# Input stage of an eight-core transformer kernel: engine order, epsilon adds and warm-up matmuls rearranged

**Profile.** One profiled execution on the slowest core, in us unless ns is written; L12 is line 12 of the kernel. 1 busy time (PEld: TensorE's weight loads), 2 busy tenths in 40 slices (PEclk: granted clock), 3 DMA queues, 4 the chain that ended last, 5 costly groups with the idle time before them and its releaser, 6 DMA issues. The chain is left out here.

```text
span 363.3 us, 6757 instructions; the slowest of 8 cores (361.6 to 363.3 us)
## 1 busy us (share of the span) xinstructions
PE 345.3 (95%) x2182; PEld 285.5 (79%) x2182; DVE 258.9 (71%) x638; ACT 226.4 (62%) x525; POOL 198.7 (55%) x206
## 2 busy tenths in 40 slices
PE   7998899999999989999999999999999887999997
PEld 7775678888888887778888888889798666787786
DVE  4788797778785854789787768565567955778635
ACT  2679775766685556577567658455732657787623
POOL 2424668777788235357777788916761313434500
PEclk9999999999999999999999999999999998999999
DMA  6100000000000020000000000006300000000000
GB/s 171 56 0 1 2 0 2 1 1 3 0 2 0 0 63 6 2 0 2 1 1 2 1 2 0 3 0 186 107 0 2 1 2 0 3 2 2 2 2 15
DMA packets 6987, 5.83 MB, mean 16 GB/s; under 512 B 1060, under 2 KB 6438, under 8 KB 6824
## 3 DMA queue, kind: packets, MB, share of 16 engines
q1 hardware_dynamic: 6948, 5.39, 5.4%
q10 hardware_dynamic: 4, 0.00, 0.0%
HBM read 5.26 MB, written 0.13 MB: 15 GB/s over the span
## 5 line engine op out<-in xcount | busy, mean ns | idle before, releaser
L1159 POOL TENSOR_TENSOR g_dgl<-g_dg,g_dgh 128x512 fp32r<-128x512 f32 x28 | 36.2, 1294 | 21.8 <-ACT g_dgh L1227 21.8
L1159 POOL TENSOR_TENSOR g_dul<-g_du,g_duh 128x512 fp32r<-128x512 f32 x32 | 41.5, 1296 | 5.4 <-ACT g_duh L1221 5.4
L1159 POOL TENSOR_TENSOR g_hl<-work,g_hh 128x512 fp32r<-128x512 f32 x32 | 41.5, 1295 | 3.2 <-ACT g_hh L1240 3.2
L1207 ACT ACTIVATE work<-g_G 128x512 f32<-128x512 f32 x30 | 18.0, 600 | 36.7 <-PE g_G L67 36.5
L2112 POOL TENSOR_SCALAR t_pr<-t_pr,t_rinv 128x256 f32<-128x256 f32 (+1 forms) x32 | 18.3, 585 | 28.7 <-DVE t_rinv L2312 28.6
L1491 DVE TENSOR_TENSOR g_hTl<-g_H,g_hTh 128x512 fp32r<-128x512 f32 x31 | 21.4, 690 | 17.7 <-ACT g_hTh L1234 17.6
L1470 DVE SCALAR_TENSOR_TENSOR work<-work,g_G 128x512 f32<-128x512 f32 x30 | 20.5, 682 | 12.4 <-ACT work L1207 9.4
L1227 ACT ACTIVATE g_dgh<-g_dg 128x512 fp32r<-128x512 f32 x32 | 20.3, 634 | 10.0 <-DVE g_dg L1521 10.0
L2140 ACT ACTIVATE t_pr<-t_pr,t_nmin 128x256 f32<-128x256 f32 (+1 forms) x32 | 19.5, 611 | 9.3 <-DVE t_nmin L2304 9.3
L1521 DVE TENSOR_TENSOR g_dg<-g_B,g_w 128x512 f32<-128x512 f32 x32 | 21.8, 682 | 4.1 <-PE g_B L67 4.1
L1234 ACT ACTIVATE g_hTh<-g_H 128x512 fp32r<-128x512 f32 x31 | 18.8, 606 | 6.9 <-PE g_H L1343 6.9
(11 more groups left out here) (452 smaller groups left out, 1106.0 us busy)
## 6 DMA issues: line engine op xcount, KB each, us to landing
raw_wqkv<-in_w_qkv SPq DMA_DIRECT2D x1, 1536.0 KB, 8.3
x<-in_x SPq DMA_DIRECT2D x4, 256.0 KB, 5.5
raw_we<-in_We SPq DMA_DIRECT2D x1, 512.0 KB, 5.1
wout<-in_w_out SPq DMA_DIRECT2D x1, 512.0 KB
mask<-in_mask SPq DMA_DIRECT2D x1, 384.0 KB
gv<-in_ttt_gate SPq DMA_DIRECT2D x1, 256.0 KB, 5.7
gv<-in_ttt_val SPq DMA_DIRECT2D x1, 256.0 KB, 5.9
proj<-in_ttt_proj SPq DMA_DIRECT2D x1, 256.0 KB, 6.2
```

Source lines behind the costliest of these rows:

```text
L1159: pool.tensor_tensor(dst, src, high.bitcast(F32), ALU.subtract).then_inc(made, 1)
```

**Timings so far.**

- times of 3 runs: 364.91, 365.3, 404.62 us
- time of the profiled execution: 365.06 us
- its span, slowest core: 363.3 us (cores 361.6 to 363.3)
- PE / DVE / ACT / POOL busy over the span: 95% / 71% / 62% / 55%
- granted TensorE clock, 0 to 40 us: 1.00 in every stretch of 2 us
- PE busy, 0 to 40 us: 35.36 us
- DVE / ACT / POOL busy, 0 to 40 us: 29.85 / 26.84 / 15.22 us
- first gate matmul starts: 24.35 us

**Reference program.**

```python
def attn_a(x, ...):                         # x: layernormed tokens, 2048 x 128
    q, k, v = split(x @ qkv_w + qkv_b)
    q = q / (norm(q, per head of 8) + 1e-06) * qn_scale + qn_bias
    k = k / (norm(k, per head of 8) + 1e-06) * kn_scale + kn_bias
    def loss(p):
        h = swish(k @ p['gate']) * (k @ p['val'])
        return mean((h @ p['proj'] - v) ** 2)
    for _ in range(2):                      # two steps of training, weights 128 x 512
        theta = theta - 0.1 * newton_schulz(grad(loss)(theta))
    h_q = swish(q @ theta['gate']) * (q @ theta['val'])
    return h_q @ theta['proj'] @ proj_w + proj_b

x = x + attn_a(layernorm(x))                # layernorm: (x - mean) / sqrt(var + 1e-5)
x = x + mixture(layernorm(x))               # 8 experts, 2 chosen
x = x + attention(layernorm(x))             # 16 heads, block-causal
x = x + mixture(layernorm(x))
```

**Patch.** VectorE's list handles group 0 up to its norm first and norms group 1 (which GpSimd did) as well as groups 0 and 3. The layernorm epsilon becomes the bias of ScalarE's square root, and the 1e-6 of the head norms is added by ScalarE for unit 0 and the query, and by GpSimd for units 1 to 3. Unit 0 is turned twice, into two PSUM banks, so that ScalarE and VectorE each read their own. The division of unit 1 moves ahead; the copy of projT and the taking of values 1 move from ScalarE to VectorE; scaling of unit 1 moves one slot ahead, projh one back. The gate and value weights are loaded before x of group 3 and the narrow columns. The dummy matmuls before the first gate go from 10 to 4, those at the start from 15 to 9, and 7 after the first projection to 3.

```diff
@@ loads
         load_x(2)
+        sp.dma_start(k.gv[:, 0:HID], k.a["ttt_gate"]).then_inc(f["gv"], 16)
         load_x(3)
+        sp.dma_start(k.gv[:, HID:2 * HID], k.a["ttt_val"]).then_inc(f["gv2"], 16)
         for n, name in enumerate(("qn_scale", "qn_bias", "kn_scale", "kn_bias")):
             sp.dma_start(self.narrow[:, n:n + 1], column(k.a[name])).then_inc(f["cols"], 16)
-        sp.dma_start(k.gv[:, 0:HID], k.a["ttt_gate"]).then_inc(f["gv"], 16)
-        sp.dma_start(k.gv[:, HID:2 * HID], k.a["ttt_val"]).then_inc(f["gv2"], 16)
@@ on_pool, pool_in_slot
         pool.wait_ge(f["bias2"], 1)
+        pool.wait_ge(self.s_xn[0], 1)
...
-        self.norm(pool, 1)
         for n in range(2):
             half = slice(n * HID, (n + 1) * HID)
+            pool.wait_ge(self.s_xn[1 + 2 * n], 1)
             pool.wait_ge(f["gvh"], n + 1)
             pool.tensor_tensor(k.gvl[:, half], k.gv[:, half], k.gvh[:, half].bitcast(F32), ALU.subtract).then_inc(f["gvl"], 1)
+        pool.wait_ge(f["rt"], 1)
+        for i in range(1, self.GROUPS):
+            self.guard_beside(pool, i)
@@ norm_root, length, guard
-        act.activation(k.rstd[:, self.rows(g)], k.guarded[:, self.rows(g)], ACT.Sqrt).then_inc(self.s["dev"], 1)
+        act.activation(k.rstd[:, self.rows(g)], k.moments[:, self.rows(g), 1], ACT.Sqrt, bias=self.eps[:, :]).then_inc(self.s["dev"], 1)
...
-        act.activation(self.ssq[:, i, :], self.ssq[:, i, :], ACT.Sqrt).then_inc(self.s["rt"], 1)
+        act.activation(self.ssq[:, i, :], self.ssq[:, i, :], ACT.Sqrt).then_inc(self.s["len"], 1)
+
+    def guard(self, act, i):
+        act.wait_ge(self.s["len"], i + 1)
+        act.activation(self.ssq[:, i, :], self.ssq[:, i, :], ACT.Identity, bias=self.tiny[:, :]).then_inc(self.s["rt"], 1)
+
+    def guard_beside(self, pool, i):
+        pool.wait_ge(self.s["len"], i + 1)
+        pool.tensor_scalar(self.ssq[:, i, :], self.ssq[:, i, :], 1e-6, 0.0, ALU.add, ALU.add).then_inc(self.s["rt"], 1)
@@ on_scalar
         self.keep_xT(act, 0)
         self.norm_root(act, 1)
+        self.high_weights(act, 0, "gv")
+        self.square(act, 0)
         self.norm_root(act, 2)
-        self.square(act, 0)
...
+        self.keep_xT(act, 1)
+        self.norm_root(act, 3)
+        self.high_weights(act, 1, "gv2")
         self.norm_shifted(act, 2)
-        self.norm_root(act, 3)
-        self.keep_xT(act, 1)
-        self.keep_xT(act, 2)
         self.square(act, 1)
         self.length(act, 0)
+        self.guard(act, 0)
+        self.keep_xT(act, 2)
+        self.keep_xT(act, 3)
+        self.length(act, 1)
         act.wait_ge(f["pT"], 1)
-        for dst in (k.projT, k.pTh):
-            act.activation(dst[:, :], self.p_bank, ACT.Copy).then_inc(f["pTs"], 1)
-        self.keep_xT(act, 3)
+        act.activation(k.pTh[:, :], self.p_bank, ACT.Copy).then_inc(f["pTs"], 1)
         self.square(act, 2)
...
-        self.length(act, 1)
         self.scaled(act, 0)
         self.square(act, 3)
@@ scalar_in_slot
         if s == 0:
             self.take_values(act, 0, "vTa")
+            self.scaled(act, 1)
+        elif s == 1:
             act.activation(flat(k.projh[:, :, :]), flat(k.proj[:, :, :]), ACT.Copy).then_inc(f["projh"], 1)
-            self.take_values(act, 1, "vTa")
-        elif s == 1:
             self.high_rows(act, 0)
-            self.scaled(act, 1)
@@ project, turn_unit, on_tensor
-        else:
-            pe.wait_ge(self.s["xTs"], i + 1)
         pe.matmul(bank, self.ones_r[:, :], self.bias2[...], start=True, stop=False)
+        if i < self.QUERY:
+            pe.wait_ge(self.s["xTs"], i + 1)
...
-        for n in range(RT):
-            last = pe.transpose(self.T[i][:, n * P:n * P + P], self.unit[i][:, n * P:n * P + P], self.k.ident[:, :])
+        for bank in [self.T[i]] + [self.K[0]] * (i == 0):
+            for n in range(RT):
+                last = pe.transpose(bank[:, n * P:n * P + P], self.unit[i][:, n * P:n * P + P], self.k.ident[:, :])
...
-        idle(self.K[0], 15)
+        idle(self.K[0], 9)
...
-        idle(self.K[3], 7)
+        idle(self.K[3], 3)
         self.turn(pe, 1)
+        self.project(pe, 1)
...
         self.values(pe, 0)
         pe.wait_ge(f["xTs"], self.GROUPS)
-        idle(self.X[0], 10)
+        idle(self.X[0], 4)
@@ on_vector, vector_in_slot
-        for g in range(self.GROUPS):
-            dve.wait_ge(self.s_x[g], 16)
-            self.k.variances(dve, ln, self.rows(g), f["var"])
-            self.invert(dve, g, ln)
-            if g in (0, 3):
-                self.norm(dve, g)
+        self.stats(dve, 0)
+        self.aggregate(dve, 0)
+        self.invert(dve, 0)
+        self.norm(dve, 0)
+        self.stats(dve, 1)
+        self.aggregate(dve, 1)
+        self.stats(dve, 2)
+        self.invert(dve, 1)
+        self.norm(dve, 1)
+        self.aggregate(dve, 2)
+        self.stats(dve, 3)
+        self.invert(dve, 2)
+        self.aggregate(dve, 3)
         self.sum_squares(dve, 0)
-        self.divide(dve, 0, ln)
+        self.invert(dve, 3)
+        self.norm(dve, 3)
+        self.sum_squares(dve, 1)
+        self.divide(dve, 0)
         dve.wait_ge(f["spread"], 1)
         dve.tensor_copy(self.spread[:, :], self.T[0][:, 0:4]).then_inc(f["spread"], 1)
-        self.sum_squares(dve, 1)
+        self.divide(dve, 1)
         self.sum_squares(dve, 2)
-        self.first_T(dve, ln)
+        self.first_T(dve)
         self.sum_squares(dve, 3)
-        self.divide(dve, 1, ln)
+        self.first_low_T(dve)
...
         if s == 0:
-            self.divide(dve, 2, self.ln)
+            self.divide(dve, 2)
+            dve.wait_ge(self.s["pTs"], 1)
+            dve.tensor_copy(self.k.projT[:, :], self.p_bank).then_inc(self.s["pTs"], 1)
         elif s == 1:
-            self.divide(dve, 3, self.ln)
+            self.divide(dve, 3)
+            self.take_values(dve, 1, "vTs")
```

More of the change, by code:

```diff
@@ L647, in __init__ @@
         self.s_sw, self.s_error = s_sw, s_error
-        names = ("zero w bias vbias bias2 cols gv gv2 gvl proj projl pTl cst rep var dev root shift spread xT xTs kq sq ss rt unit turned kT kTh kTl "
+        names = ("zero w bias vbias bias2 cols gv gv2 gvl proj projl pTl cst eps rep stat var dev root shift spread xT xTs kq sq ss len rt inv unit turned kT kTh kTl "
                  "back kh kl vT vTa vTs pT pTs projh gvh").split()
@@ L652, in __init__ @@
         self.s_xn = [k.sem(f"f_xn{g}") for g in range(self.GROUPS)]
-        self.s_ln = k.sem("f_ln")
-        k.front_sems = k.sems[-(len(names) + 2 * self.GROUPS + 1):]
+        k.front_sems = k.sems[-(len(names) + 2 * self.GROUPS):]
         sb = lambda n, s, d=F32: c.enter_context(nc.sbuf_tensor("f_" + n, s, d))
@@ L662, in __init__ @@
         self.shift = sb("shift", [P, NT])
+        self.eps, self.tiny = sb("eps", [P, 1]), sb("tiny", [P, 1])
         with ExitStack() as shared:
@@ L735, in on_pool @@
         pool.memset(bias[:, :], 0.0).then_inc(f["zero"], 1)
+        pool.memset(self.eps[:, :], LN_EPS).then_inc(f["eps"], 1)
+        pool.memset(self.tiny[:, :], 1e-6).then_inc(f["eps"], 1)
         pool.memset(ones[:, :], 1.0).then_inc(f["cst"], 1)
@@ L762, in pool_in_slot @@
             pool.tensor_tensor(k.pTl[:, :], k.projT[:, :], k.pTh[:, :].bitcast(F32), ALU.subtract).then_inc(f["pTl"], 1)
-            pool.wait_ge(f["projh"], 1)
-            pool.tensor_tensor(flat(k.projl[:, :, :]), flat(k.proj[:, :, :]), flat(k.projh[:, :, :]).bitcast(F32), ALU.subtract).then_inc(f["projl"], 1)
         elif s in (1, 2, 3):
             self.low_T(pool, s)
+            if s == 1:
+                pool.wait_ge(f["projh"], 1)
+                pool.tensor_tensor(flat(k.projl[:, :, :]), flat(k.proj[:, :, :]), flat(k.projh[:, :, :]).bitcast(F32), ALU.subtract).then_inc(f["projl"], 1)
         elif s == NT + 5:
@@ L832, in on_scalar @@
         act.activation(self.ones_r[:, :], k.ones[0:BOTH, :], ACT.Copy)
+        act.wait_ge(f["eps"], 2)
         self.norm_root(act, 0)
@@ L837, in on_scalar @@
         self.norm_root(act, 1)
+        self.high_weights(act, 0, "gv")
+        self.square(act, 0)
         self.norm_root(act, 2)
-        self.square(act, 0)
-        act.wait_ge(f["gv"], 16)
-        act.activation(k.gvh[:, 0:HID], k.gv[:, 0:HID], ACT.Copy).then_inc(f["gvh"], 1)
+        self.keep_xT(act, 1)
+        self.norm_root(act, 3)
+        self.high_weights(act, 1, "gv2")
         self.norm_shifted(act, 2)
-        self.norm_root(act, 3)
-        self.keep_xT(act, 1)
-        self.keep_xT(act, 2)
         self.square(act, 1)
         self.length(act, 0)
+        self.guard(act, 0)
+        self.keep_xT(act, 2)
+        self.keep_xT(act, 3)
+        self.length(act, 1)
         act.wait_ge(f["pT"], 1)
-        for dst in (k.projT, k.pTh):
-            act.activation(dst[:, :], self.p_bank, ACT.Copy).then_inc(f["pTs"], 1)
-        self.keep_xT(act, 3)
+        act.activation(k.pTh[:, :], self.p_bank, ACT.Copy).then_inc(f["pTs"], 1)
         self.square(act, 2)
```

(92 more changed lines are left out.)

**Predicted.** It took the first 40 of 363 us as what changes, bound by when VectorE and ScalarE have group 0's keys ready, then by the first slots. 365.1 - 0.9 - 0.6 + 0.5 gave 364.1; predicted 364.0 us, between 362.5 and 365.5.

**Effect.** The kernel needs nearly the same time, 0.41% more.

The kernel after takes 366.64 us (366.48 to 366.77), the kernel before 365.14 us on the same chip: 1.0041 of the time of before, 95% interval 1.0025 to 1.0057. It is slower by 1.5 us where 1.1 us less was forecast, and it lies outside the range of 362.5 to 365.5 us. (The 404.62 us among the times of before is a run in a slower state of the chip and is left out.)

A forecast was written before the change was run, and what follows sets the result against it.

The forecast's parts named there:

- The dummies: Ahead of the first gate matmul: six of ten dummies go, 1.4 us by the row, only part counted; gate 0.9 us earlier.
- a shift at the front passes to the end one for one: Beyond slot 5 the lists are the same, so a shift at the front should reach the end in full.
- The front: Before the first slots: unit 0 some 0.7 us earlier, first gate 0.9 (near 23.4), VectorE's first product some 0.6 more.
- What the first slots give back: Slots 0 and 1: VectorE gets projT copy (about 0.6 us) and a value bias (0.74), returning perhaps half to all of 0.6.
- The strongest way to the other side: VectorE, close to full at 26 to 35 us, is stretched by copy, bias and late units 2 and 3: 366.2 us.

**Why the prediction was wrong.**

The main cause: the change cuts the dummy matmuls ahead of the first turn (the transposes of group 0's norm) from 15 to 9, and on some of the eight cores TensorE then has not reached its full rate when they end. On cores 4, 5 and 7 of the profiled execution the nine, which stand as 18 records, took 4.21 us, all of them slow, TensorE stood idle for 0.6 to 0.7 us, and the turns and projections up to between 14.1 and 14.9 us ran at about half rate (the turn in 1.11 instead of 0.66 us, the projection in 2.07 instead of 1.16). Their first gate matmul started at 24.6 instead of 22.0 us; this is called a late start below. With the 15 put back alone, the kernel took 364.62 us, 0.9997 of before (0.9987 to 1.0007), where the kernel after had 1.0041 (1.0025 to 1.0057). With the cut made alone in the kernel before, that one took 367.09 us, 1.0061 (1.0046 to 1.0076). Both directions agree.

Point by point:

- **The dummies.** The prediction counted removed dummies only as time saved ahead of the first gate, and left those at the start out of its sum. This is the step that failed. The row that warned of it stood in the trace before: on core 4 TensorE ran 4 or 5 instructions in each half microsecond up to 7.0 us and 7 from then on, still under the 30 records; 18 would have ended at 6.2 us.
- **One core stood for eight.** The sum was made for one core. On the undisturbed cores, those without a late start or a fall of the granted clock, its total came near: they gained 1.4 us (361.8 to 360.4), where 1.1 was forecast. That is partly luck, as both what the front gained and what the first slots gave back, below, were forecast too small. The step that a shift at the front passes to the end one for one held: these cores were 1.4 us ahead at a turn near 41 us (41.35 instead of 42.77), and 1.4 us at the end. The metric takes the slowest, and a risk that strikes three of eight cores is the metric's normal case. In each of the five timed executions of the kernel after the longest core spans 364.7 to 365.0 us at a mean clock of 0.991 to 0.995, as cores 4 and 7 do in the profiled one with a late start and a fall.
- **The front.** Forecast: the division that ends group 0's unit 0.7 us and the first gate matmul 0.9 us earlier, and VectorE's first product of the gradient phase another 0.6 us. Measured on an undisturbed core: 2.0 and 2.4 us, and the product at 24.13 instead of 26.82 us, another 0.3 us. The direction was right and the size too small; the sum of squares no longer waits behind four groups of statistics (12.33 instead of 15.69 us), and the low part took 0.68 instead of 1.35 us.
- **What the first slots give back.** Forecast: about 0.5 us, from the copy and the bias added to VectorE. Measured: 1.0 us on every core, as the way from the first gate matmul to the turn near 41 us took 19.4 instead of 18.4 us. The way was another. VectorE stood idle for 1.81 us in front of the values of group 2, whose matmul the change had moved a slot later, and TensorE then waited 1.44 and 2.06 us. With this matmul alone put back, both waits were gone and the kernel took 365.70 us, 1.0023 (1.0007 to 1.0038), with the late starts still there. So this loss is real, and the smaller of the two (0.9 us undone, against 2.0 with the 15 dummies). Whether the copy and the bias cost anything by themselves was not tried.
- **The falls of the granted clock.** Behind the wait of 2.06 us, near 41 us, the granted clock falls on some cores (0.66 from 45 to 50 us on core 4). In the four profiled executions with this wait (the kernel after; the same with 15 dummies; with 12; with the later dummies put back), 15 of 32 cores fell between 40 and 50 us. In the four without it (the kernel before; the same with 9 dummies; the kernel after with the values matmul put back, alone and with 15 dummies), none of 32 did. A fall cost 1.7 us: cores 4 and 5 had their first gates within 0.1 us of each other, core 4 fell, and they ended at 365.0 and 363.3 us. The prediction had no term for it. But falls elsewhere went away at the same time: TensorE stands idle for 1.95 to 1.97 us near 300 us in all eight executions, and behind it 21 of the 32 cores without the wait near 41 us fell, against 3 of the 32 with it (5 of 8 in the kernel before, none in the kernel after). Counting both places, 21 cores of 32 and 17 of 32 fell at least once. So the falls moved more than they grew in number, and they explain little of the difference between the kernels.
- **The account.** Slowest core before: 361.8 undisturbed + 1.5 for a fall near 300 us = 363.3. After: 360.4 + 2.9 for the late start (core 5, 363.3) + 1.7 for the fall near 45 us = 365.0. The difference is 1.7 us, where the medians differ by 1.5: the late start adds 2.9 and the exchange of one fall for another 0.2, against the 1.4 gained.
- **The strongest way to the other side.** It was named as VectorE's slots between 26 and 35 us, stretched by the added copy and bias to 366.2 us. The time, 366.64 us, came near that number by luck: VectorE stood idle for 1.81 us within these slots, and with the 15 dummies alone put back the loss was gone.

With both losses undone (15 dummies, and the values matmul of group 2 a slot earlier) the kernel took 363.98 us, 0.9971 of before (0.9961 to 0.9981), close to the 364.0 us predicted. The rest of the reordering is thus worth about 1 us, near the sum of the prediction, and the change as made turned it into a loss. That this is a different kernel from the one predicted, and that the terms of the sum were off in both directions, makes the match of the two numbers luck in part.

What stays open: which cores fall near 45 or 300 us in an execution, why one core falls behind 2 us of idle time and another does not, and why the falls near 300 us are rare in the kernels with the wait near 41 us. The kernel with both repairs was expected at 363.4 us at most and took 363.98; six of its eight cores fell near 300 us, the shorter of the other two took 360.3 us and the longest of the six 362.2, and this is where the missing 0.6 us most likely lie.

**What to carry to other kernels.**

Dummy matmuls at the start of a kernel are sized by when TensorE's rate rises, on the core where it rises last, not by when the first real operand is ready; look at every core's durations, and shorten them only with the worst core in hand (here twelve were enough where nine were not). In a kernel timed by the slowest of eight cores, a stretch without matmuls can cost twice, by its length and by a fall of the clock behind it, here 1.7 us behind 2 us of idle time on 15 of 32 cores; before such a fall is counted as a loss, look whether falls elsewhere in the kernel went away, as those near 300 us did here. When a producer is moved later in one engine's list (values 2 here), look for the in-order consumer on another engine that now stands in front of unrelated work.

**What was not expected of the hardware.**

- TensorE's rise to full rate at the start came at different times on different cores of the same execution: 30 dummy records took 5.02 to 6.56 us with the 15 put back, and 18 took 3.92 to 4.21 us in the kernel after.
- In these first microseconds the column of the granted clock says 1.00 while matmuls run at about half rate; the fall at 45 us and the one at 10 us of the kernel before with nine dummies do stand in it (0.66 and 0.50). The same projection of 8 matmuls took 2.07 us under the 1.00 and under the 0.50. The Trainium skill warns of such records in "TensorE: Matmul & The Clock Gate" (Part 1, the caveats on the trace), which calls the clock events "observed to be unreliable"; here the late starts, with turns of 1.11 us under a granted 1.00, agree with that.
- After an idle stretch the rate does not fall at once: on core 1 of the kernel before with nine dummies, after 1.72 us of idle time, the turn still ran in 0.66 us, and the matmuls from 9.14 us on ran slow (the projection in 2.07 instead of 1.16 us).
- The same idle stretch of TensorE, 1.95 to 1.97 us near 300 us, had a fall of the granted clock behind it on 24 of 64 cores, and on 21 of these 24 in kernels without the wait near 41 us.
